# A four-layer decoder on 8 cores: table loads by name, weights split by first use, convolution by shifted adds, tokens stationary in the first expert product, and new orders of merging

## Chip, cores and metric

The kernel runs on the 8 cores of one Trainium2 chip. Every core runs the same program on its own four of 32 sequences (128 tokens of 128 features each); nothing is exchanged between cores. The metric is the device time of the slowest core, in microseconds (us).

## What is computed

Two decoder layers, each of three blocks, with a layer norm after each residual sum:

```
# layer 0
x = LN(x + mamba(x));  x = LN(x + cross(x, ctx, mask));  x = LN(x + expert_choice(x))
# layer 1
x = LN(x + linear_attn(x)); x = LN(x + heads_attn(x, ctx)); x = LN(x + mixture(x))

# mamba, the part that is changed
proj = rmsnorm(x) @ in_proj_w.T ; z, x_ssm, B, C, dt_raw = split(proj)
x_conv = silu(conv_b + sum_{k<4} shift(x_ssm, 3-k) * conv_w[:, k])   # causal, per channel
dt = softplus(dt_raw + dt_bias); dA = exp(-exp(A_log) * dt)
...
# expert choice: each of 8 experts takes its best 32 of a sequence's 128 tokens
probs = softmax(x @ gate_w); g, m = top_k(probs.T, 32); xin = x[m]
h = gelu(xin @ w1) ;  out[m] += g * (h @ w2)          # w1: 8 x 128 x 512, w2: 8 x 512 x 128
```

## The kernel before

A core works on two lanes, 0 and 1, of two sequences each. A lane's matrices are 128 partitions by 256 columns (two sequences side by side). All products are f32, which TensorE runs as two passes, but for the bf16 ones of the heads; transposes, products with `ident`, take one pass. Each lane has four PSUM banks of 128x512 f32.

Each engine has a list of steps (`run("pe", [...])`, and so on) that both lanes go through in the same order. `TURNS` holds one string for each engine: a 0 or a 1 says which lane takes its next step there. A letter in the string of TensorE is a dummy product (`idle`, line 415) of 128x512 bf16 into the bank that the letter names. So the order on each engine is fixed when the program is written, and an engine waits in that order. Semaphores carry the dependences: `at(g, step)` waits for a step of lane g, `sig(step, g)` reports it. `READERS` says who reads a bank last.

Steps that the text speaks of:

- Loads. SyncE issues 18 loads in one order: `x` of lane 0, then `shapes` (constants and small vectors), `mamba` (input projections), `conv` (the four taps spread over partitions and columns), `x` of lane 1, `rows`, context, `cross`, and the large expert weights. TensorE begins when `mamba` has landed, with the product that makes `w_gram` (L403).
- Norm and transpose. `m_stats` and `m_norm` (DVE, L894 to L945), with a power on POOL (`m_rstd`, L1496) between; then `m_xt`: transposes on TensorE (L422) and a scaled copy on ScalarE (ACT, L1326), which makes `T`.
- Convolution. `conv_weights` (L956) multiplies the projection's weights by each tap on DVE; `m_xs` (L460) then makes the convolved projection as 8 products a lane, four taps for each of two channel halves c, accumulated in PSUM. `m_u` (ACT, L1314) moves them out with the bias.
- The rest of mamba: `m_dt...` (small vectors on DVE; `Exp` L1338 and `Ln` L1342 on ACT), `m_tanh` (L1346), `m_rd0` on POOL (L1533) and `m_rd1` on ACT (L1353), `m_tz` (L1359), `m_seg` (L497), `m_l0` and `m_l1` (`Exp`, L1364), `m_mix` (DVE, L1040), `m_yb` (L516: 64 stationary columns, the two halves of the output's partitions in turn), `m_skip` and `m_gate` (L1051, L1055), `m_out` (L525). `set_stack` is a memset of `KS` on POOL (L1509).
- Expert choice: `f_top` (DVE, L1110 and L1113) marks the best tokens; `f_gather` (L594) picks them; `f_up` (L619) is the first product, with 128x128 blocks of `w1` stationary and the 64 tokens of an expert moving, so that the hidden features lie on partitions; `f_gelu` (ACT, L1399) writes `HID`; `f_down` (L638) is the second product with 32 tokens stationary; `f_add` (L651) puts the tokens back. Steps `f_up` p = 0 to 3 each take two experts.
- Function tables: ACT loads one set of functions at a time. No load is written in the program; one is placed ahead of each function that the set present lacks (rows ACT_TABLE_LOAD).

Of the kernel before, what the change touches and what calls it, by code (L numbers as in the profile page):

```python
# [18 lines left out]
ALU = mybir.AluOpType  # L19
# [8 lines left out]
P = 128  # L28
GB = 2
# [14 lines left out]
SLOTS = 6  # L44
KROWS = SLOTS * HD
# [27 lines left out]
    "mixture_bias": {"b2": P},  # L73
}
# [11 lines left out]
                 " m_dt_ratio m_dt_log1p m_dt_done m_decay m_half m_xh m_gram_sb m_sz m_dtx0 m_dtx1 m_mix0 m_mix1"  # L86
# [6 lines left out]
    "choice_pe": "f_xt f_g f_pt f_st f_cum f_xi f_up0 f_up1 f_wt f_up2 f_up3"  # L93
# [3 lines left out]
                  + " f_mask f_slot f_onehot f_xi_sb0",  # L97
# [14 lines left out]
    "m_xt": (0, "m_xt_sb"), "m_xs0": (1, "m_u0"), "m_dt": (3, "m_dt_sb"),  # L112
    "m_xs1": (2, "m_u1"), "m_bc": (0, "m_bc_sb"), "m_gram": (0, "m_gram_sb"), "m_z": (3, "m_sz"),
# [5 lines left out]
    "f_st": (1, "f_mask"), "f_cum": (0, "f_slot"), "f_xi": (2, "f_xi_sb1"), "f_wt": (3, "f_wt_sb"), "f_up0": (1, "f_act0"),  # L119
    "f_up1": (0, "f_act1"), "f_up2": (1, "f_act2"), "f_up3": (0, "f_act3"), "f_down0": (3, "f_y_sb0"),  # L120
# [27 lines left out]
}
# [1500 lines left out]
```

## Time and profile before

| | us |
|---|---|
| median of 3 runs | 156.15 (155.97 to 156.21) |
| the profiled execution | 155.88 |
| its span: the page's core; all cores | 152.7; 151.7 to 153.4 |

| engine | busy us on the page's core | share |
|---|---|---|
| TensorE, products | 134.3 | 88% |
| VectorE (DVE) | 85.3 | 56% |
| ScalarE (ACT) | 74.4 | 49% |
| GpSimd (POOL) | 30.6 | 20% |

The span is from a core's first to its last instruction; the execution's time lies 2.5 us over the span of its slowest core (core 6, 153.4 us), and the views below are of that core. In the views of the trace a product of two passes counts twice, and buffers of the two lanes have the same name. A row of the timeline gives the start, the busy time of a run of like instructions and their count; matmuls overlap, so the time of one pass is read from one run's start to the next.

### The profile page before, as it was taken

The numbers are of one execution on the slowest core, as the hardware profiler recorded it, in microseconds if no ns is written. First come the engines' busy times: TensorE is split into PE (matmuls) and PEld (weight loads), VectorE is DVE, ScalarE is ACT, GpSimd is POOL, SyncE is SP. The second block draws the span as 40 slices with busy tenths as digits, with TensorE's granted clock in tenths as the row PEclk, the third lists the DMA queues.
The fourth block names the chain that finished last, engine by engine and source line by source line (L and its number), as shares of the span: only waits on it lengthen the run. The fifth ranks groups of instructions, "written<-read, shape, count | busy, mean of one in ns | idle before, by whom it ended". The sixth has DMA issues, their size and how long they took to land.

```text
span 152.7 us, 3187 instructions; the slowest of 8 cores (151.7 to 153.4 us)
## 1 busy us (share of the span) xinstructions
PE 134.3 (88%) x1239; PEld 101.9 (67%) x1239; DVE 85.3 (56%) x306; ACT 74.4 (49%) x161; POOL 30.6 (20%) x50
## 2 busy tenths in 40 slices
PE   0079999997988999999999999999999999999960
PEld 0068875735634699889998478565446579889960
DVE  3148475875867552634015766798922638244683
ACT  3015899755123158522893252435669743772200
POOL 0107527740650210022100310130000110000011
PEclk9999999999999999999999999999999999999997
DMA  5899999994182000000000000000000000000002
GB/s 103 226 217 312 322 327 322 362 307 143 52 200 58 4 0 0 4 2 4 0 0 4 0 2 4 0 0 2 6 4 4 0 0 0 4 0 2 0 0 69
DMA packets 5046, 11.71 MB, mean 77 GB/s; under 512 B 546, under 2 KB 3560, under 8 KB 4648
## 3 DMA queue, kind: packets, MB, share of 16 engines
q1 hardware_dynamic: 5032, 11.52, 25.3%
q8 instruction: 9, 0.15, 0.4%
q14 instruction: 5, 0.04, 0.1%
HBM read 10.44 MB, written 1.05 MB: 75 GB/s over the span
## 4 chain that ended last, share of the span: by engine, by line
PE 62%; DVE 15%; ACT 11%; issue 4%; DMA 4%; SPq 1%; POOLq 0%; POOL 0%; DVEq 0%; ACTq 0%
PE bank L619 7%; PE bank L830 7%; PE bank L849 6%; PE bank L415 5%; PE bank L422 4%; DMA w_mamba<-in_w_mamba 4%; PE bank L638 4%; DVE sm L889 4%; PE bank L427 3%; PE bank L717 3%; PE bank L440 3%; PE bank L460 3%; PE bank L782 2%; DVE small L1113 2%; PE bank L433 2%
## 5 line engine op out<-in xcount | busy, mean ns | idle before, releaser
L1503 POOL TENSOR_TENSOR sm<-mv,neg_half 128x2 f32<-128x2 f32 x12 | 8.4, 696 | 75.6 <-DVE mv L897 75.6
L415 PE MATMUL bank<-w_shapes 128*128 128x512 bf16 x63 | 17.8, 381 | 0.0
L619 PEld LDWEIGHTS bank<-A,w_choice 128*128 128x128 f32 x128 | 15.1, 192 | 0.4 <-DVE A L1132 0.3
L619 PE MATMUL bank<-A,w_choice 128*128 128x64 f32 x128 | 15.2, 272 | 0.1
L1467 ACT ACTIVATE HF<-bank,w_shapes 128x256 f32<-128x256 f32 x24 | 9.9, 474 | 8.3 <-PE bank L830 5.3
L1314 ACT ACTIVATE A<-bank 128x256 f32<-128x256 f32 (+1 forms) x14 | 5.3, 382 | 15.4 <-PE bank L638 4.9
L889 DVE TENSOR_REDUCE sm<-bank 128x4 f32<-128x512 f32 (+2 forms) x20 | 11.1, 601 | 2.6 <-PE bank L433 2.1
L830 PE MATMUL bank<-T,w_mixture 128*128 128x256 f32 x48 | 12.0, 385 | 0.1
L849 PEld LDWEIGHTS bank<-w_mixture,HF 128*128 128x128 f32 x96 | 11.5, 192 | 0.2
L849 PE MATMUL bank<-w_mixture,HF 128*128 128x128 f32 x96 | 11.6, 276 | 0.0
L913 DVE TENSOR_SCALAR X<-R,mv,sm 128x128 f32<-128x128 f32 x24 | 7.5, 354 | 5.8 <-POOL sm L1503 5.7
L830 PEld LDWEIGHTS bank<-T,w_mixture 128*128 128x128 f32 x48 | 8.5, 190 | 1.4 <-ACT HF L1467 0.5
L460 PE MATMUL bank<-T,w_taps 128*128 128x256 f32 (+3 forms) x32 | 9.2, 427 | 0.0
L1314 ACT ACTIVATE T<-bank 128x256 f32<-128x256 f32 x10 | 3.8, 381 | 10.8 <-PE bank L422 10.8
L1282 DVE SCALAR_TENSOR_TENSOR R<-bank,sm,R 128x128 f32<-128x128 f32 x24 | 7.0, 343 | 3.7 <-PE bank L849 3.4
L460 PEld LDWEIGHTS bank<-T,w_taps 128*128 128x128 f32 x32 | 7.0, 225 | 1.6 <-issue 0.5
L415 PEld LDWEIGHTS bank<-w_shapes 128*128 128x128 bf16 x63 | 5.7, 101 | 3.6 <-issue 0.6
L638 PE MATMUL bank<-w_choice_down,HID 128*32 128x128 f32 x256 | 7.8, 274 | 0.0
L403 PE MATMUL bank<-w_mamba 128*128 128x128 f32 x2 | 0.8, 501 | 7.9 <-DMA w_mamba<-in_w_mamba 7.9
L638 PEld LDWEIGHTS bank<-w_choice_down,HID 128*32 128x32 f32 x256 | 6.7, 110 | 0.2
L1399 ACT ACTIVATE HID<-bank 128x512 f32<-128x512 f32 x8 | 4.7, 597 | 4.2 <-PE bank L619 4.2
L894 DVE BATCH_NORM_STATS2 st<-R 128x6 f32<-128x128 f32 x24 | 5.8, 285 | 0.5
(219 smaller groups left out, 264.8 us busy)
## 6 DMA issues: line engine op xcount, KB each, us to landing
w_choice<-in_w_choice SPq DMA_DIRECT2D x1, 2064.0 KB, 15.2
w_choice_down<-in_w_choice_down SPq DMA_DIRECT2D x1, 2048.0 KB, 20.4
w_mixture<-in_w_mixture SPq DMA_DIRECT2D x1, 1552.0 KB, 26.0
KS<-k_parts SPq DMA_DIRECT2D x4, 192.0 KB, 3.9
w_select<-in_w_select SPq DMA_DIRECT2D x1, 672.0 KB, 21.8
w_conv<-in_w_conv SPq DMA_DIRECT2D x1, 512.0 KB, 7.6
k_parts<-KPART SPq DMA_DIRECT2D x4, 128.0 KB, 3.4
w_mamba<-in_w_mamba SPq DMA_DIRECT2D x1, 400.0 KB, 6.2
```

The source lines that it names most:

```text
L415: mm(bank[g][k][:], dense[:, 0:P], dense, start=True, stop=True)
L460: last = mm(xs[:, :, ago:], w_taps[:, TAPS - 1 - ago, c * P:(c + 1) * P], T[g][:, :, :P - ago], start=(ago == 0), stop=(ago == TAPS - 1), ...
L619: last = mm(bank[g][1 - p % 2][:, spot:spot + SLOT], w1[:, e, f * P:(f + 1) * P], tokens, start=True, stop=True, skip_group_check=True)
L638: last = mm(bank[g][3 - half][32 * q:32 * q + 32, b * P:(b + 1) * P], HID[g][:, 2 * half + q // 2, spot:spot + CAP], w2[:, 4 * half + q, f ...
L830: last = mm(bank[g][e % 2][:, f * W:(f + 1) * W], we1[:, e, f * P:(f + 1) * P], flat(T[g]), start=True, stop=True)
L849: last = mm(bank[g][3 - e % 2][:, b * P:(b + 1) * P], HFW[g][:, e % 4, f * W + b * P:f * W + (b + 1) * P], we2[:, e, f, :], start=(f == 0) ...
L889: return dve.tensor_reduce(out_, in_, AX.X, op, negate=negate)
L913: dve.tensor_scalar(X[g][:, b, :], R[g][:, b, :], mv[g][:, b, 0:1], sm[6][g][:, b:b + 1], ALU.subtract, ALU.mult).then_inc(sig(f"n{n}_row{ ...
L1282: last = dve.scalar_tensor_tensor(R[g][:, b, :], bank[g][3 - e % 2][:, b * P:(b + 1) * P], sm[6][g][:, b * NE1 + e:b * NE1 + e + 1], R[g][ ...
L1314: act.activation(dst(g), bank[g][k][0:rows, 0:cols], ACT.Identity if bias is not None else ACT.Copy, scale=scale, **kw).then_inc(sig(step, ...
L1467: act.activation(HFW[g][:, e % 4, f * W:(f + 1) * W], bank[g][e % 2][:, f * W:(f + 1) * W], ACT.Gelu, bias=piece["b1"][:, FT1 * e + f:FT1 ...
L1503: pool.tensor_tensor(sm[6][g][:, 0:GB], mv[g][:, :, 1], neg_half[:], ALU.pow)\
```

## The change

Five things are changed. The loads are divided anew: a parcel `first` (identity, norm weight, taps, `A_log`, `dt` and B/C projections) comes straight behind `x` of lane 0, then `mamba` (the input projection alone), `x` of lane 1, `shapes`; the parcel `conv` is gone. Table sets are named and loaded by the program (`with_table`), each where the step before it in ACT's order ends, ahead of that step's wait; `Exp` and `Ln` of mamba share one set. The convolution is one product for each half (`m_xs`), which ACT moves out with scale and bias for the newest tap, and six shifted multiply-adds on DVE from PSUM (`m_taps`). In `f_up` the tokens are stationary (64 columns) and the weights move (256 columns), two experts in the two halves of the partitions; `f_turn` transposes the activated result back, 4 transposes a step, and `f_hid` on DVE copies it to `HID`. TensorE begins with 13 dummy products from a buffer that DVE fills. All five strings of `TURNS` are new.

```diff
 PIECES = {
+    "first": {"ident": P, "normw": 1, "dtb": GB * HS, "A_log": HS, "convb": NC, "taps": NC * TAPS, "dtT": 32,
+              "bc": 2 * P},
...
-    "mamba": {"dtT": 32, "inT": 4 * P, "bc": 2 * P},
-    "conv": {"taps": TAPS * NC * P},
+    "mamba": {"inT": 4 * P},
...
+TABLES = {
+    "exp_and_others": (ACT.Exp, ACT.Tanh),
+    "natural_log_exp_and_others": (ACT.Exp, ACT.Ln),
+    "gelu_and_others": (ACT.Gelu, ACT.Tanh),
+    "gelu_apprx_tanh_and_others": (ACT.Gelu_apprx_tanh, ACT.Tanh),
+}
...
     "dve":
-        "0010100101000100011000111100010011010000100110011111111111000000011010011010111001001001000111111111"
-        "00001111011010000101001101011101",
+        "0010010001010001011011100101101001100011010010100101101111010100110001100001101001101011100100010100"
+        "011111111100001111010101100001010101011101",
...
             load_x(0)
-            load_weights("shapes")
-            load_weights("mamba")
-            load_weights("conv")
-            load_x(1)
+            load_weights("first")
+            load_weights("mamba")
+            load_x(1)
+            load_weights("shapes")
...
+            pe.wait_ge(warm_set, 1)
+            for _ in range(WARMUP):
+                mm(bank[1][0][:], dense[:, 0:P], dense, start=True, stop=True)
...
-            def m_xs(c, n):
+            def m_xs(c):
                 def step(g):
+                    pe.wait_ge(*loaded("mamba"))
+                    wide(g, 1 + c, w_in[:, (NC + c) * P:(NC + c + 1) * P], flat(T[g]), f"m_xs{c}")
...
-                    e = 2 * p + n
-                    tokens = A47[g][:, 2 + e // 4, e % 4 * SLOT:(e % 4 + 1) * SLOT]
-                    for f in range(FT0):
-                        spot = n * FT0 * SLOT + f * SLOT
-                        last = mm(bank[g][1 - p % 2][:, spot:spot + SLOT], w1[:, e, f * P:(f + 1) * P], tokens,
+                    hidden = slice(n * HID0 // 2, (n + 1) * HID0 // 2)
+                    for e in (2 * p, 2 * p + 1):
+                        tokens = A47[g][:, 2 + e // 4, e % 4 * SLOT:(e % 4 + 1) * SLOT]
+                        rows = slice(e % 2 * SLOT, (e % 2 + 1) * SLOT)
+                        last = mm(bank[g][1 - p % 2][rows, hidden], tokens, w1[:, e, hidden],
                                   start=True, stop=True, skip_group_check=True)
...
+            def f_turn(p):
+                def step(g):
+                    pe.wait_ge(*at(g, f"f_act{p}"))
+                    for f in range(FT0):
+                        last = tr(bank[g][1 - p % 2][:, f * P:(f + 1) * P], HFW[g][:, 2 + p % 2, f * P:(f + 1) * P],
+                                  ident)
+                    last.then_inc(sig(f"f_t{p}", g), 1)
...
+            def m_taps(g):
+                for ago in range(1, TAPS):
+                    for c in range(NC):
+                        dve.wait_ge(*(at(g, f"m_u{c}") if ago == 1 else at(g, f"m_tap{c}{TAPS + 1 - ago}")))
+                        u = A[6 + c][g][:, :, ago:]
+                        dve.scalar_tensor_tensor(u, seqs(bank[g][1 + c][:, 0:W])[:, :, :P - ago],
+                                                 piece["taps"][:, (c + 1) * TAPS - 1 - ago:(c + 1) * TAPS - ago], u,
+                                                 ALU.mult, ALU.add).then_inc(sig(f"m_tap{c}{TAPS - ago}", g), 1)
...
+            def f_hid(p):
+                def step(g):
+                    dve.wait_ge(*at(g, f"f_t{p}"))
+                    dve.tensor_copy(HID[g][:, p, :], bank[g][1 - p % 2][:]).then_inc(sig(f"f_hid{p}", g), 1)
...
+            def with_table(func, name=None):
+                if now[0] is None or func not in TABLES[now[0]]:
+                    now[0] = name or next(n for n, functions in TABLES.items() if func in functions)
+                    act.preload_act_table_set(now[0])
...
+            with_table(ACT.Ln)
...
             def m_u(c):
-                return move(tile_of(6 + c), 1 + c, f"m_u{c}", f"m_xs{c}", piece["convb"][:, c:c + 1])
+                return move(tile_of(6 + c), 1 + c, f"m_u{c}", f"m_xs{c}", piece["convb"][:, c:c + 1],
+                            piece["taps"][:, (c + 1) * TAPS - 1:(c + 1) * TAPS])
```

What the orders move is seen at three places. In these rows a suffix _0 or _1 is the lane, and a name without one belongs to either. The first is ACT in mamba, from `T` of lane 0 on; before:

```order
L1336 ACTIVATE neg_a_exp<-w_rows 128x4
L1338 ACTIVATE sm_0<-sm_0 128x8
L1342 ACT_TABLE_LOAD
L1342 ACTIVATE sm_0<-sm_0 128x8
L1326 ACTIVATE T<-bank,w_shapes 128x256
L1314 ACTIVATE A_0<-bank,w_shapes 128x256 x2
L1346 ACT_TABLE_LOAD
L1346 ACTIVATE HF<-A_0 128x512
```

and with the change (L1369 is `Exp`, L1374 `Ln`, L1379 `m_tanh`):

```order
L1369 ACTIVATE sm_0<-sm_0 128x8
L1374 ACTIVATE sm_0<-sm_0 128x8
L1346 ACTIVATE A_0<-bank,w_first 128x256 x2
L1358 ACTIVATE T<-bank,w_first 128x256
L1332 ACT_TABLE_LOAD
L1379 ACTIVATE HF<-A_0 128x512
```

The load between `Exp` and `Ln` is gone, and the load ahead of `m_tanh` follows `T` of lane 1. The second place is DVE, where lane 0 goes from its gate `m_sz` to `m_skip`; before:

```order
L1023 SCALAR_TENSOR_TENSOR A_0<-HF,bank 128x512
L1032 TENSOR_TENSOR A_0<-bank,sm_0 128x256 x2
L995 SCALAR_TENSOR_TENSOR sm_1<-sm_1 128x8
L998 TENSOR_TENSOR sm_1<-sm_1 128x8
L1001 SCALAR_TENSOR_TENSOR sm_1<-sm_1 128x8
L1005 TENSOR_TENSOR sm_1<-sm_1,neg_a 128x8
L1007 TENSOR_SCALAR sm_1<-sm_1 128x8
L1040 TENSOR_TENSOR HT<-HF 128x512 x2
L1051 SCALAR_TENSOR_TENSOR A_0<-A_0,a_half,bank 128x256 x2
```

and with the change (L971 is `m_taps`, L1056 `m_mix`, L1029 `m_silu`, L1067 `m_skip`):

```order
L1048 TENSOR_TENSOR A_0<-bank,sm_0 128x256 x2
L1056 TENSOR_TENSOR HT<-HF 128x512
L971 SCALAR_TENSOR_TENSOR A_1<-bank,w_first,A_1 128x2x127 x2
L971 SCALAR_TENSOR_TENSOR A_1<-bank,w_first,A_1 128x2x126 x2
L971 SCALAR_TENSOR_TENSOR A_1<-bank,w_first,A_1 128x2x125 x2
L1056 TENSOR_TENSOR HT<-HF 128x512
L1011 SCALAR_TENSOR_TENSOR sm_1<-sm_1 128x8
...
L1029 SCALAR_TENSOR_TENSOR A_1<-HF,A_1 128x512
L1067 SCALAR_TENSOR_TENSOR A_0<-A_0,a_half,bank 128x256 x2
```

Between lane 0's two `m_mix` steps now stand the six shifted adds of lane 1, and its small vectors and `m_silu` stand ahead of lane 0's `m_skip`. The third place is TensorE in the experts; before:

```order
L619 MATMUL bank<-A_0,w_choice 128x64 x12
L422 MATMUL bank<-w_shapes,X 128x128 x2
L619 MATMUL bank<-A_0,w_choice 128x64 x4
L433 MATMUL bank<-w_choice,T 128x8 x2
L603 MATMUL bank<-w_shapes,A_0 128x128 x4
L619 MATMUL bank<-A_0,w_choice 128x64 x8
L575 MATMUL bank<-w_shapes,sm_1 16x128
L619 MATMUL bank<-A_0,w_choice 128x64 x8
L638 MATMUL bank<-w_choice_down,HID 32x128 x32
```

and with the change (L624 is `f_up`, L636 `f_turn`, L653 `f_down`, L608 `f_turn_back`; `w_first` holds the identity):

```order
L624 MATMUL bank<-w_choice,A_0 64x256 x4
L624 MATMUL bank<-w_choice,A_1 64x256 x8
L636 MATMUL bank<-w_first,HF 128x128 x4
L653 MATMUL bank<-w_choice_down,HID 32x128 x16
L608 MATMUL bank<-w_first,A_1 128x128 x4
L636 MATMUL bank<-w_first,HF 128x128 x4
L653 MATMUL bank<-w_choice_down,HID 32x128 x48
L636 MATMUL bank<-w_first,HF 128x128 x8
```

The products with 64 or 32 stationary columns now stand in more and shorter runs, with transposes of 128 stationary columns between them.

## Rows read from the trace of the kernel before

**Rows 1.** The chain that ended last, to 60 us (start, us, what).
```profile
1.64 6.66 DMA w_mamba<-in_w_mamba
...
12.26 4.12 PE bank L460 x12
...
17.98 1.28 ACT L1346
...
21.94 1.28 ACT L1342
...
23.46 1.28 ACT L1364
...
54.27 2.86 PE bank L619 x24
...
58.94 1.28 ACT L1384
```

**Rows 2.** Loads: KB, us from issue to landing (x of both lanes: the median).
```profile
w_shapes<-in_w_shapes SPq DMA_DIRECT2D x1, 318.5 KB, 4.4
A<-in_x SPq DMA_DIRECT2D x2, 128.0 KB, 4.8
```

**Rows 3.** Timeline to 16 us (start us, us, engine, line; idle before it, releaser).
```profile
2.86 0.49 DVE L894 BATCH_NORM_STATS2 st<-A 128x6 f32<-128x128 f32 x2 [1.77 <-DMA A<-in_x]
4.84 0.48 DVE L945 TENSOR_SCALAR R<-A,sm 128x128 f32<-128x128 f32 x2 [0.88 <-POOL sm L1496]
9.66 0.47 ACT L1326 ACTIVATE T<-bank,w_shapes 128x256 f32<-128x256 f32 x1 [0.21 <-PE bank L422]
12.86 1.84 POOL L1509 MEMSET KS<- 128x1024 f32 x2
12.95 1.89 DVE L945 TENSOR_SCALAR R<-A,sm 128x128 f32<-128x128 f32 x2 [0.52 <-POOL sm L1496]
```

**Rows 4.** Products of the convolution over the run: ns of one, least, median, most.
```profile
L460 PE MATMUL bank<-T,w_taps x32: 372/378/634, 12.1 to 24.9; 128*128 128x256 f32 x8, 128*128 128x254 f32 x8, 128*128 128x252 f32 x8, 128*128 128x250 f32 x8
```

**Rows 5.** Timeline of ACT and DVE in mamba, 24 to 31 us.
```profile
24.75 1.08 ACT L1364 ACTIVATE HF<-bank 128x512 f32<-128x512 f32 x2
27.75 0.87 DVE L1051 SCALAR_TENSOR_TENSOR A<-A,a_half,bank 128x256 f32<-128x256 f32 x2 [1.06 <-PE bank L516]
28.65 0.69 DVE L1055 TENSOR_TENSOR A<-A 128x512 f32<-128x512 f32 x1
30.67 0.42 DVE L924 SCALAR_TENSOR_TENSOR R<-bank,R 128x256 f32<-128x256 f32 x1 [0.19 <-POOL KPART L1543]
```

**Rows 6.** Timeline of TensorE, runs of passes by width, 20 to 85 us.
```profile
20.38 1.01 PE L460 MATMUL bank<-T,w_taps 128*128 128x252 f32 x4
21.23 0.60 PE L489 MATMUL bank<-w_shapes,A 128*128 128x128 f32 x4
21.66 1.03 PE L460 MATMUL bank<-T,w_taps 128*128 128x256 f32 x4
...
25.49 1.10 PE L427 MATMUL bank<-CT,w_cross 128*128 128x256 f32 x4 [0.17 <-ACT HF L1364]
26.52 1.09 PE L516 MATMUL bank<-HT,A 128*64 128x128 f32 x16
27.55 0.71 PE L474 MATMUL bank<-A,T 128*128 128x128 f32 x4
...
61.23 1.90 PE L619 MATMUL bank<-A,w_choice 128*128 128x64 f32 x16
63.06 1.95 PE L638 MATMUL bank<-w_choice_down,HID 128*32 128x128 f32 x64
...
83.41 1.14 PE L651 MATMUL bank<-A,HF 128*128 128x128 f32 x8
```

**Rows 7.** Timeline of DVE, lane 0's selection.
```profile
46.80 0.28 DVE L1105 COPY small<-bank 16x128 f32<-16x128 f32 x1 [0.37 <-PE bank L575]
51.80 0.69 DVE L1125 TENSOR_TENSOR A<-sm,w_shapes 128x512 f32<-128x512 f32 x1
```

More of the change, by code:

```diff
@@ L44 @@
 SLOTS = 6
+WARMUP = 13
 KROWS = SLOTS * HD
@@ L234, in decoder @@
         ones = sb("ones", [P, 1])
-        table = sb("table", [P, 1])
+        warm = sb("warm", [P, BW // 2])
         neg_half = sb("neg_half", [P, GB])
@@ L343, in load_weights @@
             def load_weights(part):
-                src = w[part].partition_broadcast(P) if part in ("conv", "rows") else w[part]
+                src = w[part].partition_broadcast(P) if part == "rows" else w[part]
                 sp.dma_start(wt[part][:], src).then_inc(weights_in[part], 16)
@@ L494, in step @@
                 def step(g):
+                    pe.wait_ge(*loaded("shapes"))
                     pe.wait_ge(*at(g, f"m_rd{b}"))
@@ L867, in _ @@
                 f_xt, f_gates, f_prob_t, f_marks_t, f_count, f_gather,
-                *halves(f_up, 0), *halves(f_up, 1), f_turn_back, *halves(f_up, 2), *halves(f_up, 3), *quarters(f_down, 0),
+                *halves(f_up, 0), *halves(f_up, 1), f_turn_back, f_turn(0), f_turn(1), *halves(f_up, 2), *halves(f_up, 3),
+                f_turn(2), f_down(0, 0), f_down(0, 1), f_turn(3), f_down(0, 2), f_down(0, 3),
                 *quarters(f_down, 1), f_add,
@@ L880, in _ @@
         def _(dve):
+            dve.memset(warm[:], TWO_ONES).then_inc(warm_set, 1)
             dve.memset(ones[:], 1.0).then_inc(constants, 1)
@@ L1302, in _ @@
         def _(act):
+            now = [None]
+            def with_table(func, name=None):
[3 more added lines that the diff above has]
+            with_table(ACT.Ln)
             act.wait_ge(constants, N_CONSTANTS)
-            act.activation(table[:], ones[:], ACT.Exp)
             act.wait_ge(gram_weight, 1)
             act.activation(w_gram[:], bank[1][3][:, 0:P], ACT.Copy).then_inc(gram_weight_sb, 1)
-            act.wait_ge(*loaded("shapes"))
+            act.wait_ge(*loaded("first"))
+            act.activation(neg_a_exp[:], piece["A_log"], ACT.Exp).then_inc(scaled, 1)
             def move(dst, k, step, produced, bias=None, scale=1.0, rows=P, cols=W):
@@ L1340, in m_dt_ln @@
             def m_dt_ln(g):
+                with_table(ACT.Ln)
                 act.wait_ge(*at(g, "m_dt_one"))
@@ L1349, in m_rd1 @@
             def m_rd1(g):
+                act.wait_ge(*loaded("shapes"))
                 act.wait_ge(*at(g, "m_decay"))
@@ L1356, in m_tz @@
             def m_tz(g):
+                with_table(ACT.Tanh)
                 act.wait_ge(*at(g, "m_xh"))
@@ L1362, in step @@
                 def step(g):
+                    with_table(ACT.Exp)
                     act.wait_ge(*at(g, f"m_seg{b}"))
@@ L1374, in c_exp @@
             def c_exp(g):
+                with_table(ACT.Exp)
                 act.wait_ge(*at(g, "c_max"))
@@ L1382, in f_gexp @@
             def f_gexp(g):
+                with_table(ACT.Exp)
                 act.wait_ge(*at(g, "f_gsub"))
@@ L1407, in l_kexp @@
             def l_kexp(g):
+                with_table(ACT.Exp)
                 act.wait_ge(*at(g, "l_kv"))
@@ L1414, in l_qexp @@
             def l_qexp(g):
+                with_table(ACT.Exp)
                 act.wait_ge(*at(g, "l_q"))
@@ L1438, in step @@
                 def step(g):
+                    with_table(ACT.Exp)
                     act.wait_ge(counted["x_b"][g], n // 2 + 1)
@@ L1451, in e_xt @@
             def e_xt(g):
-                act.activation(table[:], ones[:], ACT.Gelu)
+                with_table(ACT.Gelu)
                 move(t_of, 1, "e_xt_sb", "e_xt")(g)
             def e_tanh(g):
+                with_table(ACT.Tanh)
                 act.wait_ge(*at(g, "e_far"))
@@ L1528, in m_rd0 @@
             def m_rd0(g):
+                pool.wait_ge(*loaded("shapes"))
                 pool.wait_ge(*at(g, "m_decay"))
```

88 lines of the change are left out of this document (35 added, 53 removed).

## Prediction

> **What bounds the kernel now.** I read the chain that ended last first, then the timeline of each engine where the chain changes engines. The chain has three parts. Until 8.30 us it waits for a load: `mamba` is issued at 1.64 and lands 6.66 us later, and TensorE does nothing before [rows 1]. From there to 54.27 it goes from engine to engine along lane 0's small steps, with lane 1 filling in; ACT's loads of tables stand on it at 17.98, 21.94 and 23.46, 1.28 us each [rows 1]. From 54.27, the first expert product of lane 0, it is nearly all TensorE. That the expert stage is TensorE's own can be checked from its passes. A pass of `f_up` costs 0.114 us (16 from 61.23 to 63.06), one of `f_down` 0.027 (64 in 1.95 less a tail of 0.27), a transpose 0.108 (4 from 21.23 to 21.66), one of 256 columns 0.2125 (4 from 20.38 to 21.23) [rows 6]. So 128 `f_up` passes take 14.6 us, 256 `f_down` passes 6.9, and what else stands there at like prices (gather, turn-back, gates and marks of lane 1, `f_add` of both lanes, linear attention of lane 0 as far as its `l_num`) 8.0; the sum with what changes of width cost (below, 1.2) is 30.7. The stage lasts from 54.27 to 84.55, the end of lane 1's `f_add` [rows 1, 6]: 30.3. TensorE is full there, and after it both lanes go on together.
>
> **The change, part by part.** I follow lane 0 through the new orders with the old durations and note how much earlier than before each mark comes.
>
> *The head.* Before, lane 0's `T` is written from 9.66 to 10.13 [rows 3]. With the change three things could hold it. The parcel `first` (439 columns, 219.5 KB) lies between x (128 KB, there by 2.86 us) and the old `shapes` (318.5 KB, issued at 1.19, there by 5.6) [rows 2, 3]: about 4.4. The norm of lane 0 ended at 5.32, but POOL now puts a memset of `KS` (half of 1.84) straight behind the power of lane 0. Lane 1's norm met these memsets before and took 1.89 us instead of 0.48 [rows 3], so I let it end at 5.9. The 13 dummy products run from about 1.1. A warm pass of 512 bf16 columns has the cycles of one of 256 f32 columns, 0.2125 us; the first passes of the convolution show 634 ns where the later ones show 372 to 378 [rows 4], and if the difference is half the clock's speed, a slow pass costs twice as much. The 13 take 2.8 to 5.5 us and end at 3.9 to 6.6. Norm or dummies then leave TensorE free at 5.9 to 6.6, and `T` done by 7.0 to 8.4; I take 7.5, a gain of 2.6. x of lane 1, now fourth and 731 KB into the queue, should be there at 7.5; its statistics hold DVE until 8.7, so an earlier `T` would win nothing.
>
> *The convolution.* It takes 16 passes a lane from TensorE and leaves 4: 24 passes fewer, 5.1 us, and more where they were slow (12 on the chain took 4.12 [rows 1]). DVE gives up `conv_weights` and gets six adds a lane, each 0.40 by `m_skip`, the same operation from PSUM with a scalar for each partition, two in 0.87 [rows 5]: 2.4 us a lane, all on lane 0's path. ACT's move stays one operation.
>
> *The tables.* There are 12 loads before and 7 after, 5 x 1.28 = 6.4 us of ACT. On the chain stand four before. After, only the one between `m_tz` and lane 1's `Ln` does: that of `m_tanh` runs while DVE adds taps, and that of the gelu while TensorE makes the first `f_up`. So 3 x 1.28 = 3.8 us leave the path, and it is in the walk below. The Trainium skill (ScalarE: Activation LUTs, What ACT_TABLE_LOAD costs) gives a switch about 2.66 us, a load of 1283 ns and a drain of 1380. Here the row shows 1.28 in all; by the page the three would be 8.0.
>
> *Lane 0 through mamba.* `T` 7.5; statistics of lane 1 until 8.7; DVE's `dt` 0.4, ACT's `Exp`, DVE, `Ln` 0.6: 9.7. Two scaled moves let the adds begin at 10.4; six adds: 12.8; the small vectors of `dt` 1.2, `m_silu` 0.7: 14.7. Lane 1's `dt` 0.5 and `Exp` 0.2, `m_tz` 0.5, table load 1.3, `Ln` 0.2, `m_l0` 0.6: 18.0, against 25.3 before (24.75 and half of 1.08) [rows 5]. That is 7.3 earlier. Then DVE's order gives part back: `m_mix` 18.7, six adds of lane 1 until 21.1, the second `m_mix` 21.75, lane 1's small vectors and `m_silu` 23.35, `m_skip` and `m_gate` 1.55: 24.9. Before, the gate ended at 29.34 [rows 5]: 4.4 earlier. Lane 1's mask, gate and `dtx` (1.7) stand ahead of lane 0's residual, 26.6 against 30.67 [rows 5]: 4.1. Lane 1 is further ahead, by 7 to 8.
>
> *To the experts.* In cross attention `m_yb` of lane 1 (1.1 us) stands on TensorE ahead of lane 0's `c_q`, and lane 1's norm ahead of lane 0's residual on DVE; against the waits that fall away I lose 0.9: the copy that opens lane 0's selection begins at 43.55 instead of 46.80 [rows 7], 3.25 earlier. Into the selection are put lane 1's residual, statistics and norm (0.6 + 0.8 + 0.6). Its steps wait for each other, so part fills gaps, and I count 1.1. The one-hot ends at 50.4, not 52.49 [rows 7], and `f_up` begins at 52.15, not 54.27 [rows 1]. The gain at this mark is 2.1.
>
> *The expert stage.* `f_up` has 64 passes of 256 columns. Two experts use the two halves of the columns in turn, as `m_yb` does: 16 of its passes of 128 columns take 1.03 us, 0.064 each, where full-width passes of 128 take 0.108 to 0.114 [rows 6]; without the tail it is 0.055, just half. So 0.107 to 0.128 a pass, 6.9 to 8.2 us; I take 0.110, 7.0. The transposes are 32 x 0.108 = 3.5. Lane 1's three small products that now come earlier take 1.0 out. Changes of width cost: `m_yb` begins at 26.52 where the run before it ends at 26.59, not 0.21 after that run's last start, 0.17 lost; the next full-width product begins 0.21 after `m_yb`'s last start instead of 0.06, 0.15 lost [rows 6]. That is 0.3 for each narrow run. Ten stand there now, `f_up` included, and four before: 1.8 more. So passes and widths need 30.7 - 14.6 + 7.0 + 3.5 - 1.0 + 1.8 = 27.4. TensorE is no longer full: the second half of `f_up` waits for gelu, transposes and the copy, about 0.45 + 0.6 + 0.7 us, and lane 1's selection must end first. The dummies written there are 0.65, and walking the order I find 0.4 to 1.2 more; I take 0.85. The stage lasts 28.9, a gain of 1.4.
>
> DVE's eight copies, each about 0.7 (two of 256 columns take 0.87 [rows 5]), 5.6 us in all, otherwise lie beside TensorE's passes; DVE, busy for 56% of the whole span, has the room. If they were bare they would cost all that. The order behind the stage is as before but for places changed in the mixture, where TensorE is full and the work equal: nothing. Loads are 0.5 MB smaller and the large weights come earlier; of those that come after `mamba` the chain waits for none.
>
> *Sum.* 2.1 + 1.4 = 3.5 us off the profiled execution's 155.88 gives 152.4. The median of the runs is 0.3 over that execution, which the range takes in.
>
> **The rivals.** *More.* The losses between widths and the waits in the expert stage could be covered, as lane 1 comes to it far ahead: 1.8 + 1.5 less, 149.1. For it speaks that 10 us of lane 1's work is ready early; against it that each engine keeps its order. *Nothing.* The path from `f_up` to `f_down` gets 1.75 us longer in each of its four steps a lane; if two of the eight are bare beyond my 0.85, the stage gains nothing and eats the 2.1: about 155.9. *Slower.* The two halves of `f_up` don't run together. The place is `f_up`, the price 64 x (0.2125 - 0.110) = 6.6 us, and the time 159.0; from 0.110 + 3.5/64 = 0.165 us a pass it decides. Against it stands `m_yb`, the same kind of stationary operand and of output; for it only that the moving operand is a weight of 256 columns, which no row shows in that form.
>
> **How the numbers follow.** Forecast (150.7 to 154.2) 0.52; more (148.5 to 150.7) 0.20; nothing gained (154.2 to 157) 0.15; slower by the halves 0.07; slower by something in the head that I don't see 0.06. The measurement tells about 0.2% from no change, 0.3 us. The forecast, more, and nearly half of the third case are faster: 0.78; same 0.05; slower 0.17. The range 149.0 to 156.2 leaves out the lowest part of the second case, the last part of the third, and the slower ones.
>
> **What the profile after would show.** Right: lane 0's `T` near 7.5; six adds in 2.4 us; one table load between `m_tz` and `m_l0`, which ends near 18; `f_up` of lane 0 near 52; its passes 0.11 apart; lane 1's `f_add` ending near 81. Wrong: 13 dummies that outlast 6.6 us, adds slower than 0.45, pairs of `f_up` at 0.2, `f_down` waiting for a copy.

## The result, and the profile after

The changed kernel takes 152.06 us (median) where the one before, run beside it on the same chip, takes 156.17: a ratio of 0.9726, 95% interval 0.9681 to 0.9772. The forecast was 152.4. Executions in which one die ran at a lower clock are left out of all ratios. The profiled execution took 151.46 us, with a span of 149.6 on its slowest core, core 4; before it was 155.88 and 153.4 on core 6. So 3.8 us left the span, and 0.6 lay outside it: beyond the span of the slowest core stand 1.8 to 1.9 us in each counted execution of the changed kernel, but 1.8 to 3.1 in those of the kernel before that ran beside the experiments. What this stretch holds, and so the cause of these 0.6 us, is not shown. Three lines of the page:

```profile
span 149.6 us, 3151 instructions; the slowest of 8 cores (148.3 to 149.6 us)
...
PE 135.8 (91%) x1216; PEld 93.7 (63%) x1216; DVE 93.8 (63%) x323; ACT 67.6 (45%) x153; POOL 29.6 (20%) x50
...
PEclk9999996999999999999999999999999999999999
```

One slice, the seventh, has a clock of 6 tenths, where the kernel before had 9 in this part. Now the chain that ended last (start, length, what), which answers to [rows 1]:

```profile
1.19 5.52 PE bank L414 x13
...
10.48 1.75 DVE A L971 x5
...
15.63 2.07 DVE sm L1000
...
23.38 1.30 PE bank L426 x3
...
25.53 1.58 PE bank L426 x4
...
52.87 1.95 PE bank L624 x16
...
59.69 2.74 PE bank L624 x24
...
65.05 2.76 PE bank L653 x96
```

The wait for `mamba` and the twelve slow passes of the convolution are gone from it. In their place stand 13 dummies (L414) and six adds (L971). Two pieces were in no step of the forecast: a DVE instruction of 2.07 us at 15.63, and dummies (L426) at half speed from 23.38 on. Behind 52.87 it is nearly all TensorE, as before.

The first of them, in DVE's timeline (start, length, line, operation, tiles; in brackets idle time and its releaser):

```profile
15.42 0.17 DVE L997 TENSOR_SCALAR sm<-sm 128x8 f32<-128x8 f32 x1 [0.22 <-ACT sm L1369]
15.63 2.06 DVE L1000 TENSOR_SCALAR sm<-sm 128x8 f32<-128x8 f32 x1
...
17.84 0.63 DVE L1039 SCALAR_TENSOR_TENSOR A<-HF,bank 128x512 f32<-128x512 f32 x1
...
19.06 0.68 DVE L1056 TENSOR_TENSOR HT<-HF 128x512 f32<-128x512 f32 x1
19.66 2.41 DVE L971 SCALAR_TENSOR_TENSOR A<-bank,w_first,A 128x254 f32<-128x254 f32 x6
```

and POOL's at the same time:

```profile
14.08 1.79 POOL L1576 TENSOR_SCALAR PT<-w_shapes,sm 128x128 f32<-128x128 f32 x4 [5.07 <-DVE sm L1023]
15.82 0.95 POOL L1553 MEMSET KS<- 128x1024 f32 x1
16.71 0.95 POOL L1557 MEMSET VS<- 128x1024 f32 x1
```

L1000 works on 8 columns, as L997 does in 0.17 us. It ends when POOL's two fills end. Lane 0's `m_mix` (L1056) then starts at 19.06, though ACT had `m_l0` ready at 17.87.

The second, by the granted clock (the last columns of each stretch are PEclk, DMA share, GB/s):

```profile
core 4: us, PE busy (x) PEld busy (x) DVE busy (x) ACT busy (x) POOL busy (x), PEclk, DMA share, GB/s
...
21.00:22.70 1.70, 0.01 (x1) 0.00 (x0) 1.70 (x5) 0.60 (x2) 0.00 (x0) 1.00 1.03 366
22.70:25.30 2.60, 2.58 (x15) 1.67 (x16) 2.46 (x9) 2.57 (x9) 1.80 (x4) 0.64 0.96 318
25.30:27.00 1.70, 1.70 (x7) 0.80 (x5) 1.70 (x5) 0.26 (x1) 1.55 (x4) 0.54 0.91 344
```

TensorE does nothing from 21.00 to 22.70; behind that its clock falls to the lower of its two levels (1.2 GHz). In TensorE's timeline on core 4, `m_yb` of lane 0's second sequence is the L521 row and `m_out` the L530 row:

```profile
22.72 0.66 PE L521 MATMUL bank<-HT,A 128*64 128x128 f32 x8 [1.71 <-DVE HT L1056]
23.31 1.37 PE L426 MATMUL bank<-warm 128*128 128x512 bf16 x3
24.48 1.06 PE L493 MATMUL bank<-w_first,A 128*128 128x128 f32 x4
25.33 1.78 PE L426 MATMUL bank<-warm 128*128 128x512 bf16 x4
26.95 1.05 PE L530 MATMUL bank<-w_cross,A 128*128 128x128 f32 x8
```

and on core 1 of the same execution:

```profile
22.32 0.66 PE L521 MATMUL bank<-HT,A 128*64 128x128 f32 x8 [1.71 <-DVE HT L1056]
...
24.16 1.03 PE L426 MATMUL bank<-warm 128*128 128x512 bf16 x4
25.18 1.16 PE L530 MATMUL bank<-w_cross,A 128*128 128x128 f32 x8
```

All eight cores wait the same 1.71 us. On cores 0, 2 and 4 the clock falls and `m_out` begins 4.2 us after `m_yb`; on the other five it doesn't, and `m_out` begins 2.9 us after. On core 4 the gate ended at 25.53, so the seven dummies, at half speed, held `m_out` back by 1.4 us.

Where TensorE is full, the rows that answer to [rows 6]:

```profile
52.87 1.95 PE L624 MATMUL bank<-w_choice,A 128*64 128x256 f32 x16
...
59.62 2.81 PE L624 MATMUL bank<-w_choice,A 128*64 128x256 f32 x24
62.36 0.66 PE L636 MATMUL bank<-w_first,HF 128*128 128x128 f32 x4
62.95 1.08 PE L653 MATMUL bank<-w_choice_down,HID 128*32 128x128 f32 x32
```

16 passes of `f_up` in 1.95 us, less a tail of 0.38, are 15 steps of 0.105. From the first of them to the end of lane 1's `f_add` at 80.81 it is 27.9 us, and TensorE is busy for 27.87.

For the whole chip the cleanest reading is three lengths, as medians over the eight cores of the profiled execution, beside the median time of the runs:

| kernel | first `f_up` at | first `f_up` to the end of lane 1's `f_add` | lane 1's `f_add` to the end | time, median |
|---|---|---|---|---|
| before | 53.40 | 30.29 | 68.81 | 156.17 |
| changed | 52.03 | 27.92 | 68.83 | 152.06 |
| changed, run once more (e1_same) | 52.87 | 27.92 | 68.83 | 151.82 |
| e2_filled_gap | 52.16 | 27.93 | 68.83 | 151.51 |
| e3_memsets_later | 50.89 | 27.93 | 68.84 | 149.92 |
| e4_both | 51.75 | 27.93 | 68.82 | 152.08 |
| e5_old_product | 52.48 | 31.53 | 68.82 | 155.33 |
| e6_halves_apart | 52.75 | 28.02 | 68.84 | 151.87 |
| e7_load_ahead_of_l0 | 52.18 | 27.93 | 68.82 | 151.48 |
| e8_no_dummies_ahead | 53.19 | 27.93 | 68.81 | 152.53 |
| e9_one_half | 52.42 | 34.55 | 68.84 | 158.32 |
| e10_head_13 | 50.54 | 27.93 | 68.84 | 149.98 |
| e11_head_11 | 50.37 | 27.93 | 68.82 | 149.41 |

The last two lengths hardly move unless the product itself is changed. Whatever happens ahead of `f_up` reaches the end undiminished.

### The profile page after: what moved, and what is told of

Its sections match the earlier page's. It is cut to its first block, busy times and chain, and to the rows that moved or that the text cites. A ratio compares the mean times of both kernels' runs of the same rounds, so it can differ in the third digit from the quotient of the medians.

```text
span 149.6 us, 3151 instructions; the slowest of 8 cores (148.3 to 149.6 us)
## 1 busy us (share of the span) xinstructions
PE 135.8 (91%) x1216; PEld 93.7 (63%) x1216; DVE 93.8 (63%) x323; ACT 67.6 (45%) x153; POOL 29.6 (20%) x50
## 4 chain that ended last, share of the span: by engine, by line
PE 64%; DVE 19%; ACT 8%; issue 5%; POOL 2%; POOLq 1%; DVEq 0%; ACTq 0%
PE bank L845 7%; PE bank L426 7%; PE bank L864 6%; PE bank L653 5%; PE bank L624 5%; PE bank L414 4%; DVE sm L906 4%; PE bank L433 3%; PE bank L732 3%; DVE A L971 3%; PE bank L636 3%; PE bank L438 2%; PE bank L797 2%; PE bank L451 2%; DVE sm L1000 2%
## 5 line engine op out<-in xcount | busy, mean ns | idle before, releaser
L426 PE MATMUL bank<-warm 128*128 128x512 bf16 x83 | 24.1, 399 | 0.0
L426 PEld LDWEIGHTS bank<-warm 128*128 128x128 bf16 x83 | 7.8, 104 | 6.2 <-issue 1.4
L1154 DVE COPY HID<-bank 128x512 f32<-128x512 f32 x8 | 5.4, 686 | 7.9 <-PE bank L636 7.9
L653 PE MATMUL bank<-w_choice_down,HID 128*32 128x128 f32 x256 | 8.2, 275 | 0.0
L624 PE MATMUL bank<-w_choice,A 128*64 128x256 f32 x64 | 7.8, 385 | 0.1
L653 PEld LDWEIGHTS bank<-w_choice_down,HID 128*32 128x32 f32 x256 | 6.6, 109 | 1.1 <-issue 0.8
L414 PE MATMUL bank<-warm 128*128 128x512 bf16 x13 | 5.5, 616 | 1.2 <-DVE warm L897 1.2
L1576 POOL TENSOR_SCALAR PT<-w_shapes,sm 128x128 f32<-128x128 f32 x8 | 4.1, 522 | 10.3 <-issue 5.2
L943 DVE TENSOR_TENSOR R<-bank,R 128x256 f32<-128x256 f32 x4 | 1.7, 425 | 7.0 <-PE bank L451 7.0
```

The costliest lines, as they stand in the source:

```text
L414: mm(bank[1][0][:], dense[:, 0:P], dense, start=True, stop=True)
L426: mm(bank[g][k][:], dense[:, 0:P], dense, start=True, stop=True)
L624: last = mm(bank[g][1 - p % 2][rows, hidden], tokens, w1[:, e, hidden], start=True, stop=True, skip_group_check=True)
L653: last = mm(bank[g][3 - half][32 * q:32 * q + 32, b * P:(b + 1) * P], HID[g][:, 2 * half + q // 2, spot:spot + CAP], w2[:, 4 * half + q, f ...
```

## The experiments

e1 to e4 ran together on one chip, e5 to e8 together, and e9 to e11 together. Each ratio is to runs of the kernel before on the same chip.

**The kernel unedited.** 

> The changed kernel once more, unedited, as the mark for the runs beside it. If the time of 152.06 us (a ratio of 0.974 to the kernel before) is the kernel's own, this run gives 0.970 to 0.977. If TensorE's granted clock falls on some cores and not on others by how they happen to stand, the cores on which it falls before lane 0's m_out will again have the longest spans, though they need not be cores 0, 2 and 4 again.

Measured: 151.82 us, ratio 0.9729 (0.9695 to 0.9764). This time the clock fell on seven cores; `m_out` began 4.0 to 4.2 us after `m_yb` there. Only core 6 kept it (2.9 us), and it has the shortest span: 148.3, the others 149.2 to 150.1. So the fall isn't tied to certain cores, and in this run the cores where it happens end last. Part of that they bring from the head: their `T` begins at 6.93 to 7.70 us, that of core 6 at 6.56.

**TensorE's gap filled.**

```diff
-"...110011000b0bbb1bbbb0111..."
+"...110011000bbbbbbbb0bbb1bbbb0111..."
```

> Eight dummy products instead of one between lane 0's m_yb of its two sequences, so that TensorE stands still for about 0.2 us there instead of 1.71. Theory one (TensorE's clock falls because of that standstill, and the dummies that follow at half speed push m_out back): the granted clock stays at full on all cores, lane 0's m_out begins about 2.9 us after its m_yb1 on every core (now 4.2 on three cores and 2.9 on five), its residual at 26.8 instead of 28.1 us, and the slowest core ends 0.6 to 1.3 us earlier: 150.8 to 151.5 us. Rival (what is lost there is taken up by waits for lane 1 further on, since the three slow cores differ from the others by only 0.6 to 1.3 us in span): the residual comes earlier, the end does not, 152.1 us. Second rival (the seven more dummies hold TensorE up): m_yb1 starts later than 22.7, and the time grows by up to 1 us.

Measured: 151.51 us, ratio 0.9694 (0.9652 to 0.9736). On all eight cores `m_out` begins 2.9 us after `m_yb`, and no core's clock falls there. From core 0's timeline:

```profile
20.73 1.90 PE L426 MATMUL bank<-warm 128*128 128x512 bf16 x8
22.83 0.66 PE L521 MATMUL bank<-HT,A 128*64 128x128 f32 x8 [0.19 <-DVE HT L1056]
...
25.69 1.16 PE L530 MATMUL bank<-w_cross,A 128*128 128x128 f32 x8
```

So the standstill is what lets the clock fall, and the fall costs about 1.3 us at `m_out` on a core that has it. Half of that is taken up on the way, as the first rival says: from this `m_yb` to first `f_up` it is 30.1 us on the ten cores of the two unedited runs whose clock fell, and 29.5 on their other six and on all eight here, so 0.6 us arrive. First `f_up` comes 0.7 us earlier than in e1 in the median over the cores. The time moved by only 0.3 us, and the two intervals overlap: that the fill pays in the time isn't shown. In the span of the slowest core it does, 148.9 to 149.4 us in the executions counted, against 149.9 to 150.6 in e1; but the stretch beyond that span, 1.8 us in e1, is 1.8 to 3.1 here, and why is open.

**POOL's fills later.**

```diff
 def set_stack(g):
+    if g == 1:
+        pool.wait_ge(*at(g, "m_dt_rec"))
     pool.memset(KS[g]..., TWO_ONES)
```

> POOL's fill of KS for lane 1, and with it the one of VS for lane 0 behind it, waits until lane 1's reciprocal of dt is done, so that no fill runs beside DVE's small scaled copy of dt. Theory one (the 2.06 us of that copy are a stall behind the two fills): the copy takes 0.17 us again, lane 0's gate ends 1.1 us earlier, since m_mix0 then waits for ACT's m_l0 at 17.87 us instead of starting at 19.06; the wait of TensorE ahead of m_yb1 shrinks from 1.71 to about 0.6 us, and with it the fall of the clock may go too; the time falls by 0.6 to 2 us, to 150.1 to 151.5. Rival one (the copy waits for something else, for instance POOL's four scaled copies of tri that run ahead of the fills): it stays at 2 us, and so does the time. Rival two (lane 0 isn't what sets the end there): the copy is short, the time within 0.3 us of the unedited kernel.

Measured: 149.92 us, ratio 0.9607 (0.9574 to 0.9641). L1000 takes 0.28 us, the fill follows it, and TensorE waits 0.56 instead of 1.71. On core 0 (DVE, then POOL, then TensorE):

```profile
15.28 0.28 DVE L1000 TENSOR_SCALAR sm<-sm 128x8 f32<-128x8 f32 x1
```
```profile
15.86 0.95 POOL L1555 MEMSET KS<- 128x1024 f32 x1 [0.32 <-DVE sm L1003]
```
```profile
21.23 0.66 PE L521 MATMUL bank<-HT,A 128*64 128x128 f32 x8 [0.56 <-DVE HT L1056]
...
24.09 1.16 PE L530 MATMUL bank<-w_cross,A 128*128 128x128 f32 x8
```

The clock falls on no core there. First `f_up` is 2.0 us earlier than in e1, the time 1.9. Counted from the start of lane 0's `T`, which takes out what differs at the head, first `f_up` comes after 43.8 us on all eight cores. In the two unedited runs it is 44.9 to 45.3 where the clock didn't fall and 45.5 to 45.6 where it did: 1.1 us or a little more by the stall, 0.6 by the clock. Theory one holds; both rivals fall. POOL's four scaled copies still run beside L1000 at its start, and may be the 0.1 us that it takes over the 0.17 of lane 0's.

**Both.** 

> Both edits, the eight dummies and the later fills. If the stall and the clock are two separate losses on one path, the gains add up: lane 0's residual at about 25.7 us instead of 28.1, and 1.2 to 2.4 us less in the end, 149.7 to 150.9. If the stall causes the standstill and this the fall of the clock, the later fills alone give nearly all, and this run is within 0.3 us of that one. With the shorter wait the eight dummies (1.7 us) outlast it by about 1 us, which could cost this kernel up to 1 us against the later fills alone.

Measured: 152.08 us, ratio 0.9734 (0.9689 to 0.9779). The gains don't add up; the last sentence of the expectation came true, and more. The eight dummies outlast the shorter wait: `m_yb` of the second sequence comes 2.4 us after the first one, not 1.5. And the last step of lane 0's gate, now later, meets POOL's next work (DVE, then POOL, core 0):

```profile
24.12 1.19 DVE L1071 TENSOR_TENSOR A<-A 128x512 f32<-128x512 f32 x1
```
```profile
24.10 0.67 POOL L1584 TENSOR_TENSOR XKR<-XK,KPART 128x256 f32<-128x256 f32 x1
```

It takes 1.19 us instead of 0.69. From `T`, first `f_up` comes 0.95 us later than in e3 on seven cores: 0.87 by the dummies, and no more than 0.08 by what follows, the longer gate included. The time is 2.2 us longer. In this profiled execution core 7 was 1.5 us or more behind the others at its first `m_yb`, and that comes from the head, not from the edits: its `x` came a microsecond later than on most cores, TensorE had to wait for its norm, and the four passes of `mamba` took 1.91 us instead of 1.03. In the other executions the slowest core's span is 148.9 to 149.9 us (e3: 147.9 to 148.6), and the stretch beyond it 1.8 to 3.4 (e3: 1.8 to 1.9). Why this stretch grew stays open, as in e2.

**The old product in the new order.**

```diff
-for e in (2 * p, 2 * p + 1):
-    last = mm(bank[g][1 - p % 2][rows, hidden], tokens, w1[:, e, hidden], ...)
+for f in range(FT0):
+    last = mm(bank[g][1 - p % 2][:, spot:spot + SLOT], w1[:, e, f * P:(f + 1) * P], tokens, ...)
 # and no f_turn, no f_hid; the gelu writes HID
```

> The changed kernel with the experts' first product as before: weights stationary, 128 passes of 64 columns, the gelu written straight where f_down reads it, no transposes of the hidden rows and none of their copies; all orders as in the changed kernel. Theory one (the stage of the experts, from lane 0's first f_up to the end of lane 1's f_add, got 2.4 us shorter, 27.9 instead of 30.3, because of the new form): it is 30.0 to 30.5 again here, and the time is 153.9 to 154.4 us. Theory two (what shortened it is mainly that lane 1 arrives earlier, as the gap of 1 us between forecast and measurement suggests): the stage takes 28 to 29 us, the time 151.5 to 153. Third (the eight copies and the transposes cost more than the form saves): under 151.5.

Measured: 155.33 us, ratio 0.9971 (0.9950 to 0.9992); the stage takes 31.53 us. Theory one holds for the sign, and its size is too small: in this order the form is worth 3.6 us, not 2.4. The reason is in TensorE's rows:

```profile
53.09 3.76 PE L623 MATMUL bank<-A,w_choice 128*128 128x64 f32 x32
...
57.13 0.81 PE L425 MATMUL bank<-warm 128*128 128x512 bf16 x3
...
58.37 0.40 PE L590 MATMUL bank<-sm,w_shapes 128*128 128x16 f32 x2 [0.27 <-DVE sm L1130]
...
71.70 1.16 PE L661 MATMUL bank<-A,HF 128*128 128x128 f32 x8 [0.50 <-ACT A L1340]
```

The order's three dummies (0.65 us) stand here as in the changed kernel, and two waits (0.27 and 0.50) stand where that has its transposes; together they are about what the stage has over the 30.29 of the kernel before. So without the token-stationary product the change is worth 0.3%. All other edits taken together win 0.9 us ahead of `f_up`, and the order written for the new form loses 1.2 in the stage with the old one; the measured 0.45 us of time lie outside the span, where the cause isn't shown.

**The halves in another order.**

```diff
-for e in (2 * p, 2 * p + 1):              # one half of the hidden units
+for hidden in (first half, second half):  # one expert, e = 2 * p + n
```

> The passes of f_up ordered so that two that follow each other write the same 64 columns of the array (one expert's two halves of the hidden units, then the other's), everything else as in the changed kernel. Theory (the 0.105 us of a pass come from two experts whose passes run together in the two halves of the columns): passes 0.21 apart, 64 x 0.105 = 6.7 us more work in the stage, of which waits there take up at most 1: 157.5 to 158.6 us. Rival (a pass with half of the columns stationary is cheap by itself): spacing and time as in the changed kernel, 152 us.

Measured: 151.87 us, ratio 0.9753 (0.9722 to 0.9784); 16 passes take 1.97 us instead of 1.95. The theory as stated here fails: the order in which the program writes the halves doesn't matter. In the trace the passes start in twos in both kernels, 7 to 57 ns apart within a pair and 0.216 us from pair to pair. That leaves two readings: passes of half the columns are cheap by themselves, or a pass for the free half starts ahead of its turn.

**All passes in one half.**

```diff
-rows = slice(e % 2 * SLOT, (e % 2 + 1) * SLOT)
+rows = slice(0, SLOT)
```

> The changed kernel with both experts of a step of f_up written to the same 64 rows of the bank, so that all passes of f_up stand in the same 64 columns of the array (the second expert's hidden rows overwrite the first's, so half of the experts' product is lost). Theory (two passes run together because they stand in different halves of the columns; that their order did not matter is then TensorE taking a later pass of the free half ahead): passes 0.21 us apart, 32 passes a lane 3.4 us longer, the stage 33 to 35 us instead of 27.9 and the time 157 to 159. Rival (a pass with 64 columns stationary and 256 moving costs 0.105 us wherever it stands): 27.9 and 152 us.

Measured: 158.32 us, ratio 1.012 (1.0076 to 1.0164), the stage 34.55 us:

```profile
53.02 3.64 PE L624 MATMUL bank<-w_choice,A 128*64 128x256 f32 x16
```

(3.64 - 0.38) / 15 = 0.217 us a pass. So passes of half the columns aren't cheap by themselves: two run together where both halves are in use, and not where one is. The edit also sends both experts to the same places of the bank; that the shared half keeps the passes apart, and not the shared place, is the likelier reading, but no run separates the two.

**A table load on lane 0's way** (on the kernel with the later fills).

```diff
 def step(g):                      # m_l(b)
-    with_table(ACT.Exp)
+    if now[0] != "exp_and_others":
+        now[0] = "exp_and_others"
+        act.preload_act_table_set(now[0])
```

> The kernel with the later fills, and in it ScalarE loads its table for Exp and Tanh ahead of lane 0's m_l0 rather than behind it: seven loads as before the edit, but one more of them on lane 0's way, and none ahead of lane 1's tanh. Theory by the rows (a load is 1.28 us and nothing beside): m_l0 and with it lane 0's gate 1.28 us later, the time 150.9 to 151.4 us against 149.92. By the Trainium skill (ScalarE: Activation LUTs, What ACT_TABLE_LOAD costs), with a drain of 1.38 us more, it would be 152.3 to 152.8. Rival (DVE's six adds of lane 1 hide it, since they can't start before ACT's moves anyway): within 0.3 us of 149.92.

Measured: 151.48 us, ratio 0.9731 (0.9702 to 0.9761). First `f_up` is 1.3 us later than in e3, and 1.4 counted from `T`; the time is 1.6 longer (on another chip; by the two ratios 1.9). That is a little over what the rows gave. On core 5:

```profile
17.77 1.28 ACT L1400 ACT_TABLE_LOAD   x1
19.07 0.60 ACT L1402 ACTIVATE HF<-bank 128x512 f32<-128x512 f32 x1
```

From the load's start to that of the next work is 1.30 us. The 2.66 us that the Trainium skill states (ScalarE: Activation LUTs, What ACT_TABLE_LOAD costs) isn't what this path pays: the work ahead of the load ends at 17.76, so nothing stands before it either, and the time stays under the 152.3 that it would give.

**No dummies at the start** (on the kernel with the later fills).

```diff
-WARMUP = 13
+WARMUP = 0
```

> The kernel with the later fills and none of the 13 dummy products at the start. Theory one (the dummies, which end at 5.5 to 6.9 us by core, are what holds lane 0's first transposes, since its norm is done at 5.85 to 6.0): the transposes begin at 6.0 us on all cores, T is done near 6.9 instead of 7.3 to 8.0. Theory two (the dummies are what brings the clock up): the passes up to some later point take twice as long, 0.43 us for one of 256 columns, and the adds begin later than 10.4. If only the first holds, the time falls by 0.3 to 0.6 us to 149.3 to 149.6; if the second outweighs it, it grows by 0.5 to 2 us.

Measured: 152.53 us, ratio 0.9796 (0.9768 to 0.9824). Theory two outweighs. On core 2, the products of `mamba` and the dummies behind them:

```profile
9.57 1.91 PE L438 MATMUL bank<-T,w_mamba 128*128 128x256 f32 x4
11.28 2.34 PE L426 MATMUL bank<-warm 128*128 128x512 bf16 x5
```

In the changed kernel the same rows are 1.03 and 1.24 us. Without the dummies TensorE is still at half speed behind 11 us; the adds wait for it, and first `f_up` is 2.3 us later than in e3. Theory one gains nothing: `T` begins at 6.71 to 7.34 us, where e3 has 6.57 to 7.51.

**The head** (on the kernel with the later fills).

```diff
 def set_stack(g):
-    if g == 1: pool.wait_ge(*at(g, "m_dt_rec"))
+    pool.wait_ge(*at(g, "m_dt_rec" if g else "m_norm1"))
...
-load_weights("mamba"); load_x(1)
+load_x(1); load_weights("mamba")
```

> The kernel with the later fills, and with two edits in the head: POOL fills KS of lane 0 only after lane 0's norm is done, and x of lane 1 is loaded ahead of mamba. Theory one (the norm's 1.00 us is the same stall behind a fill): the norm takes 0.43 us and ends near 5.4 instead of 6.0. The 13 dummies still end at 5.5 to 6.9 us by core and hold the transposes, so the time is within 0.3 us of 149.92. Rival (lane 1's statistics, which now begin near 6.0 instead of 6.9 us, were what held DVE's first vectors of dt): 149.3 to 149.6.

Measured: 149.98 us, ratio 0.9588 (0.9546 to 0.9629). Lane 0's norm takes 0.48 us on all cores, so it was the same stall. In the changed kernel, core 4, it is:

```profile
4.99 1.00 DVE L962 TENSOR_SCALAR R<-A,sm 128x128 f32<-128x128 f32 x2 [0.88 <-POOL sm L1540]
```

The time is that of e3, as theory one has it. As the two ran on different chips, and by the ratios this one is 0.2% shorter with overlapping intervals, the time alone doesn't exclude the rival. The trace does: from `T` to first `f_up` it is 43.8 us on seven cores and 44.0 on one, as good as in e3, so lane 1's earlier statistics win nothing there.

> The same with 11 dummies instead of 13. Theory one (dummies are only waited for): they end by 5.9 us on every core, the first transposes begin up to 0.85 us earlier, T is done by 7.0 on all cores, and the time is 0.4 to 0.8 us shorter than 149.92. Theory two (the clock rises only after so much of work without a gap, as without dummies, where it rose behind 13 us): on some cores the clock is still low when lane 0's products come, and the time grows by 0.5 to 1.5 us on the slowest core.

Measured: 149.41 us, ratio 0.9576 (0.9522 to 0.9630). `T` begins at 6.15 to 6.96 us, where e10 has 6.28 to 7.51. Core 4, the slowest of this run:

```profile
5.46 0.48 DVE L962 TENSOR_SCALAR R<-A,sm 128x128 f32<-128x128 f32 x2 [0.88 <-POOL sm L1540]
...
6.96 0.47 ACT L1358 ACTIVATE T<-bank,w_first 128x256 f32<-128x256 f32 x1
```

Theory one for the size, with 0.6 us against e10 on the same chip, though the intervals of the two ratios overlap. Two of its marks are missed: the dummies end at 5.16 to 6.06 us, and `T` is done by 7.43. For theory two speaks core 4: its first two pairs of passes behind the dummies take 0.63 and 0.64 us where most cores have 0.38 to 0.44, so there its clock was still low, and it is the slowest of this run. This is the fastest version tried, by the two ratios 1.5% below the changed kernel.

Not tried: the six adds by themselves, against a convolution on TensorE in the new order; the new loads and the named tables by themselves; and another order of DVE around lane 1's adds. So how the 1.4 us that first `f_up` gained divide among these parts is argued from the walk, not shown.

## Why the prediction came out as it did

The median lies 0.3 us from the forecast, but that closeness is in part luck. The sum was made for the profiled execution, and against its 151.46 the forecast is 0.9 us too long. Two terms were off in opposite directions and nearly cancel: `f_up` begins 0.7 us later than forecast, and the stage is 1.0 us shorter. The other 0.6 us lie outside the span, in no term of the sum.

- *The head:* the dummies end at 6.71 us, just behind my upper bound of 6.6, and so one of the signs of being wrong that I had named (cores 2 and 4 show it; by core they end at 5.50 to 6.71); `T` is done at 7.78 (forecast 7.5). The norm beside the fill ends at 5.99 (5.9).
- *The adds:* 10.42 to 12.90 us, one each 0.40 (forecast 10.4 to 12.8).
- *Tables:* 7 loads, that between `m_tz` and `m_l0` alone on lane 0's way. `m_l0` ends at 17.87 (18.0). By rows the price was right.
- *First failed step, "DVE's order gives part back: `m_mix` 18.7":* it starts at 19.06 and ends at 19.74. I had seen a norm stretched by POOL's fills [rows 3], and priced lane 0's norm by it, but let lane 1's small vectors run beside ACT's table load at no price of their own, although the order puts two fills beside them. e3 shows what that costs.
- *Second failed step, from the gate to the residual:* the gate ends at 25.53 (24.9), which is the first miss handed on; but the residual is at 28.12 (26.6). I let DVE's 1.7 us of lane 1's work set it, with `m_out` beside them. TensorE's standstill ahead of `m_yb` got no price and no reason for having none; on three cores here, and seven in e1, the clock fell behind it, and then the dummies stood on the way. With the fills moved (e3) the residual comes at 25.81 on core 4. So without these two losses the walk would have been too slow by 0.8.
- *Cross attention:* from residual to selection 16.51 us, against 16.13 before and 16.95 in my walk: 0.4 lost, not 0.9. *Selection:* 44.63 to 51.09 is 6.46, against 5.69 [rows 7]; 0.8, not 1.1. Both terms were on the cautious side, and took up 0.8 of the miss of 1.5. Here are its first and last rows, which answer to [rows 7]:

```profile
44.63 0.28 DVE L1121 COPY small<-bank 16x128 f32<-16x128 f32 x1 [0.42 <-PE bank L580]
...
50.40 0.69 DVE L1141 TENSOR_TENSOR A<-sm,w_shapes 128x512 f32<-128x512 f32 x1
```

- *The stage:* passes at 0.105 (0.110), dummies 0.65 (0.65). `f_up` with its edges takes 7.6 us, the transposes 4.3, `f_down` 7.8 by the chain's pieces: 19.7, where passes of 7.0, 3.5 and 6.9 with the 3.0 for widths, part of which stands elsewhere, had it at 17.4 to 20.4. What failed is the term of 0.85 us for waits: TensorE is busy for 27.87 of 27.94 us, since lane 1 has work ready at every wait for gelu, transposes and copy. That much of the rival "more" came true; its other half, that the changes of width cost nothing, did not.
- *Behind it:* 68.8 us before and after, as forecast.
- *The rivals:* "slower" didn't meet its condition, and its price was right. Where the passes don't run together (e9), the stage is 6.6 us longer, as I had it, and the time 158.3 (159.0). "Nothing" needed `f_down` to wait for the copies; the trace has no such wait.

## What to carry to other kernels

A fill or copy on POOL has a place in the order like any other instruction: put it where DVE's next instructions can run beside it, and look for small DVE instructions whose length is that of POOL's work. When a stall is found on one engine, look at what it does to the next: here moving one fill brought first `f_up` 1.1 us nearer to `T`, and 0.6 more where the clock had fallen, since TensorE's standstill, the clock and the dummies hung on it. An edit made together with a new order should be undone in that order before it is credited or blamed, and each loss mended alone before two mends are put together.

## What the runs showed of the hardware

- Here POOL's fills blocked some DVE instructions entirely. A scaled copy of 8 columns took 2.06 us beside two fills of 0.95, and didn't get in between them; the norm (128 columns, twice) 1.00 beside one, 0.48 without. L1039, with one input in PSUM, kept its 0.64 beside a fill (e3). The Trainium skill (SBUF — State Buffer, Who interferes with whom) has the rule: VectorE and GpSimd share a pair of ports as an exclusive lock, taken by scaled copies in a two-port mode, and by instructions with two inputs in SBUF only against a GpSimd instruction that reads it. The trace agrees where it has such pairs: L1000 against a fill (2.06), and L1071, two inputs in SBUF, against POOL's subtraction, which reads it (1.19 for 0.69 in e4).
- The same wait of 1.71 us brought TensorE's clock to its lower level on three cores of eight in one run and on seven in another; of 0.56 us (e3) on none. In all five profiled executions with the longer wait (the changed kernel, e1, e5, e6, e9) it fell on 24 of 40 cores: on every core where the 13 dummies at the start had taken 4.98 us or more, and on none where they took 4.96 or less. So which cores it strikes goes with when their clock had risen at the start; why is not shown. At the start it rose at different moments on different cores: the 13 dummies took 4.31 to 5.52 us.
- Two passes with 64 columns stationary run together in the two halves of the array, 0.105 us each, in whichever order the program has them (e6); with all of them in one half it is 0.217 (e9). Whether TensorE starts the later one ahead of its turn can't be read from these records, which don't name the half.
